# An adaLN block with attention and routed experts: the gather, the tile layouts and the late normalisations at other places, the experts' second product with 256 columns, the value projection from high and low parts

## The chip, the cores and the metric

The kernel runs on one core of a Trainium2 chip. The metric is the device time of one launch in microseconds: 3069.18 us, the median of three runs (3060.79 to 3075.42). One more execution was recorded by the hardware profiler; it took 3064.15 us.

## What is computed

The input is `x` of 16 sequences, 256 rows, 128 columns. A first block modulates a layer norm of `x`, runs a two-level filter bank with a small linear attention, and adds the result to `x`. A second block, where nearly all the time goes, runs four transformer layers on the modulated norm of that:

```python
for l in range(4):
    h = rms(x, ln1[l])
    h = attention(h, wq[l], wk[l], wv[l], wo[l])   # 16 heads of 64, 4 key/value heads, rope, causal
    x = clip(x + h, -100, 100)
    h = rms(x, ln2[l])
    logits = h @ wr[l]                              # 8 experts, the best 2 per row
    out = sum over e of comb[..., e] * (silu(h @ wg[l][e]) * (h @ wu[l][e])) @ wd[l][e]   # 128 -> 256 -> 128
    x = clip(x + out, -100, 100)
```

The result is modulated and added to the first block's output. All is in float32.

## The kernel before, in words

**Iterations.** `NIT = 64` iterations run one after the other, sequence by sequence within each layer. One Python loop for each engine writes that engine's instructions by hand, in the order in which they run; the engines meet at semaphores. In iteration `it` each engine works on the attention of `it` ("now"), the end of `it - 1` ("old": last heads, output projection, routing) and the start of `it + 1` ("coming": norm, projections, rope). Probabilities go from VectorE (`mask_and_max`) over ScalarE (`exps`), VectorE (`invert`, a reciprocal, L1762) and GpSimd (`normalise`, L1421, four per iteration) to TensorE, which turns them (`turn_probs`, L858) and weighs the values (L879, L881).

**Experts.** After eight sequences (a batch, `HB = 8`) the rows chosen for the experts lie sorted in DRAM (`rows_in`, written by GpSimd's `scatter`, L1412). They are worked off in 20 pairs of 128-row tiles, 42 half steps, laid into the eight places (0 to 7) of the following iterations: six of them at places 0, 1, 2, 3, 5, 6 in an iteration whose number modulo 8 is 0 to 5, four where it is 6, two where it is 7; in the first batch eight in an iteration. An even half step turns rows (L977) and the gated values of the pair before (L998). An odd one runs the gate product of pair `g` (`gate_and_up`, L988 to L990) and the second product of pair `g - 1` (`down`, L1012 to L1014); VectorE's part is `gate` (L1870, L1871), ScalarE's is a tanh (L1242) and `copy_y` (L1251). Every weight and operand of these products is split into a high and a low part in the format of TensorE's fast float32 products, so each product is three: high by high, high by low, low by high. SP loads rows and weights (`fetch`, `fetch_down`) and stores results (`put_back`).

**Tiles.** Which tile holds which rows of which expert is computed on VectorE by `lay_out_tiles`, some 20 tiny dependent operations (L1820 to L1859), twice per batch: a first time after six of its eight sequences, a second time after all eight. Both calls stand in `route`, near the end of an iteration, ahead of the next one's first `mask_and_max`: the first in iterations whose number modulo 8 is 6, the second where it is 0. SP waits for the tables before it fetches.

**Gather.** From layer 1 on, GpSimd's `gather` (L1386) issues four indirect DMAs that fetch a sequence's expert rows; VectorE's `combine` (L1726) adds them in the next iteration, between places 0 and 1. In most iterations the gather stands between GpSimd's `normalise(it, 0)` and `root_routed` (L1398, L1400), which makes the factor for the routed norm: ScalarE scales with it (L1204), TensorE turns the scaled rows (L947), ScalarE copies them (L1209). Later GpSimd waits for the turned halves (a DMA inside SBUF) ahead of the rope additions (L1436).

**Banks.** The eight PSUM banks are three rings: four S (scores, projections), two T, two U. The T ring is used, in the order written by `number_slots`, by turned probabilities, values, turned norms, logits, ranks and the second product `y`. TensorE waits in `t_is_free` until ScalarE has read the use two before.

**Late normalisations.** In layer 0, for the sequences still to come, `norm_statistics` and `norm_apply` (L1690 and following) run on VectorE between the steps of the attention.

**Value projection.** `project_v` (L927) multiplies the unsplit `hT`, which ScalarE writes (L1175) beside the rounded `h_hi` (L1174), by the unsplit `wv` in full float32. The weights of the query and key projections (L918 to L920) for layers 1 to 3 are split in pieces during earlier iterations and kept in DRAM.

## Time and profile before

| | |
|---|---|
| runs, median (lowest to highest) | 3069.18 us (3060.79 to 3075.42) |
| profiled execution | 3064.15 us, span 3061.9 us |
| mean granted TensorE clock | 0.927 |
| busy, TensorE / VectorE / ScalarE / GpSimd | 2572.6 / 2390.9 / 1958.0 / 1882.3 us |
| chain that ended last, by engine | PE 35%, POOL 27%, DVE 15%, ACT 10%, issue 6%, DMA 4%, SP 3% |
| `normalise` L1421 | 512 instructions, 746.4 us, idle before 182.4 us |
| rope additions L1436 | 320, 403.1 us, idle before 518.7 us |
| gather L1386 | 192, 193.5 us |
| `down` L1012, L1013, L1014 | 640 each; 172.7, 180.8, 180.9 us |

In the profile's rows PE is TensorE's products, DVE VectorE, ACT ScalarE, POOL GpSimd, SP SyncE; L and a number is a line of the kernel. A share of busy time is a mean over stages with different limits. A timeline row gives the start, the time from the first start to the last end of a merged run of equal instructions, and in square brackets how long the engine was idle before it and what released it. TensorE's products overlap, so that their pace is read from the distance of their starts.

### The profile page before, as it was taken

What the parts mean: (1) busy time and instruction counts of PE and PEld (TensorE: products, weight loads), DVE (VectorE), ACT (ScalarE), POOL (GpSimd) and SP (SyncE); (2) the same over time, 40 slices, a digit from 0 to 9 for tenths busy, and PEclk for the clock granted to TensorE, in tenths of its full rate; (3) what the DMA queues carried; (4) which work ended last, traced back from release to release, by engine and by line L of the source; (5) the groups of instructions that cost most, each with busy time, mean ns of one, the idle gap of its engine ahead of it and who ended that gap; (6) DMA issues with size and microseconds to landing.
All of it is one profiled execution on the core that took longest, in us unless ns stands there. A gap on an engine that the chain in (4) does not pass through costs nothing.

```text
span 3061.9 us, 66630 instructions
## 1 busy us (share of the span) xinstructions
PE 2572.6 (84%) x20342; PEld 2053.4 (67%) x20342; DVE 2390.9 (78%) x8455; ACT 1958.0 (64%) x6799; POOL 1882.3 (61%) x1701
## 2 busy tenths in 40 slices
PE   2268777889899988999899988999899989998872
PEld 2256555777677776777677766777677767776662
DVE  8888888888688877888778778777788878887453
ACT  2056666676677776777677766777667766776420
POOL 1146666555667777677667766666756666666334
PEclk7589999999999999999999999999999999999875
DMA  9612223565466645665466625553455524552684
GB/s 353 239 56 81 77 87 122 195 221 193 140 196 219 199 136 174 192 212 181 157 195 215 206 86 168 188 178 120 152 183 174 174 86 157 190 186 86 221 266 115
DMA packets 295871, 518.81 MB, mean 169 GB/s; under 512 B 40736, under 2 KB 166224, under 8 KB 295136
## 3 DMA queue, kind: packets, MB, share of 16 engines
q1 hardware_dynamic: 279136, 480.97, 46.8%
q0 software_dynamic: 16384, 33.59, 3.9%
q8 instruction: 168, 2.75, 0.4%
q14 instruction: 183, 1.50, 0.2%
HBM read 323.79 MB, written 106.73 MB: 141 GB/s over the span
## 4 chain that ended last, share of the span: by engine, by line
PE 35%; POOL 27%; DVE 15%; ACT 10%; issue 6%; DMA 4%; SPq 3%; POOLq 0%; DVEq 0%; ACTq 0%
POOL arena L1421 10%; PE psum L858 8%; POOL arena L1386 5%; POOL rows_in L1412 5%; PE psum L879 5%; ACT arena L1156 5%; PE psum L832 5%; DMA arena<-arena 3%; PE psum L938 2%; POOL arena L1436 2%; PE psum L881 2%; PE psum L918 1%; PE psum L998 1%; DVE arena L1735 1%; POOL arena L1400 1%
## 5 line engine op out<-in xcount | busy, mean ns | idle before, releaser
L1156 ACT ACTIVATE arena<-arena 128x128 f32<-128x128 f32 (+1 forms) x2048 | 902.3, 446 | 60.2 <-DVE arena L1756 60.2
L1421 POOL TENSOR_TENSOR arena<-arena 128x512 f32<-128x512 f32 (+1 forms) x512 | 746.4, 1477 | 182.4 <-DVE arena L1762 182.1
L1436 POOL TENSOR_TENSOR arena<-arena 128x512 f32<-128x512 f32 x320 | 403.1, 1286 | 518.7 <-DMA arena<-arena 518.5
L1165 ACT COPY arena<-psum 128x512 f32<-128x512 f32 x768 | 432.3, 589 | 380.7 <-PE psum L858 380.1
L858 PE MATMUL psum<-arena 128*128 128x128 f32 x3072 | 465.5, 288 | 117.2 <-POOL arena L1421 100.0
L832 PE MATMUL psum<-arena 64*128 64x128 f32 (+1 forms) x4096 | 472.3, 357 | 56.8 <-DVE arena L1756 43.1
L858 PEld LDWEIGHTS psum<-arena 128*128 128x128 f32 x3072 | 356.9, 147 | 216.4 <-POOL arena L1421 135.2
L1735 DVE TENSOR_TENSOR arena<-psum,arena 128x512 f32<-128x512 f32 x640 | 398.8, 682 | 90.4 <-PE psum L920 89.7
L1756 DVE CUSTOM_DVE_ANT_0 arena<-psum,arena 128x256 f32<-128x256 f32 x1024 | 430.0, 420 | 0.0
L1156 ACT ACTIVATION_READ_ACCUMULATOR arena<-arena 128x1 f32 x2048 | 390.9, 191 | 0.0
L832 PEld LDWEIGHTS psum<-arena 64*128 64x128 f32 x4096 | 302.0, 194 | 116.7 <-issue 62.0
L879 PE MATMUL psum<-arena 128*64 128x256 f32 x2048 | 343.7, 415 | 35.9 <-DVE xT_lo L1864 35.5
L1754 DVE CUSTOM_DVE_ANT_0 arena<-psum,arena 128x128 f32<-128x128 f32 x1024 | 292.4, 286 | 33.0 <-PE psum L832 32.4
L1412 POOL DMA_INDIRECT rows_in<-arena x256 | 260.6, 1018 | 81.3 <-issue 69.6
L1766 DVE COPY arena<-psum 128x512 f32<-128x512 f32 x256 | 176.7, 690 | 126.7 <-PE psum L881 126.4
L938 PE MATMUL psum<-arena 128*128 128x128 f32 x2048 | 241.1, 276 | 6.4 <-issue 6.3
L938 PEld LDWEIGHTS psum<-arena 128*128 128x128 f32 x2048 | 235.0, 193 | 10.5 <-issue 10.5
L1386 POOL DMA_INDIRECT arena<-rows_out,arena x192 | 193.5, 1008 | 52.2 <-issue 52.2
L918 PE MATMUL psum<-h_hi,wqk_hi 128*128 128x256 f32 x640 | 201.3, 315 | 26.0 <-DVE arena L1756 24.5
L881 PEld LDWEIGHTS psum<-arena 128*64 128x64 f32 x2048 | 151.3, 141 | 80.4 <-issue 8.2
L881 PE MATMUL psum<-arena 128*64 128x128 f32 x2048 | 204.2, 278 | 0.0
L920 PE MATMUL psum<-h_lo,wqk_hi 128*128 128x256 f32 x640 | 183.3, 286 | 0.0
(209 smaller groups left out, 5462.4 us busy)
## 6 DMA issues: line engine op xcount, KB each, us to landing
gu<-gu_kept SPq DMA_DIRECT2D x320, 512.0 KB
wd<-wd_kept SPq DMA_DIRECT2D x320, 256.0 KB
arena<-arena SPq DMA_DIRECT2D x128, 384.0 KB, 3.2
arena<-arena SPq DMA_DIRECT2D x128, 256.0 KB
arena<-rows_in SPq DMA_DIRECT2D x320, 64.0 KB
rows_out<-arena SPq DMA_DIRECT2D x320, 64.0 KB
rows_in<-arena SPq DMA_DIRECT2D x34, 512.0 KB, 7.2
rows_out<-arena SPq DMA_DIRECT2D x34, 512.0 KB, 13.6
```

Source lines behind the costliest of these rows:

```text
L832: return T.matmul(psum[:, s_bank(("head", it, q, i)), cols], QKT[par][r, 2 + 2 * q + i // 2, rows * P:(rows + 1) * P], QKT[par][r, q // 2, ...
L858: mm = T.transpose(psum[:, t_bank(key), j * P:(j + 1) * P], probs[:, q, head, tile * P:(tile + 1) * P], ident)
L879: return T.matmul(psum[r, bank, c0:c0 + S], v[:, 0, kv], pt[:, 0:S], start=True, stop=False, skip_group_check=True)
L881: return T.matmul(psum[r, bank, c0 + P:c0 + S], v[:, 1, kv], pt[:, S:S + P], start=False, stop=True, skip_group_check=True)
L938: mm = T.matmul(psum[:, s_bank(("out", it)), t * P:(t + 1) * P], oT[:, c, t * P:(t + 1) * P], wo[:, c, :], start=(c == 0), stop=(c == NH / ...
L1156: ins = A.activation(a, a, ACT.Exp, bias=negmax[:, q, k:k + 1], scale=-1.0, accum_out=rowsum[:, q, k:k + 1])
L1165: A.copy(turned[:, 4 * P * i:4 * P * (i + 1)], psum[:, t_bank(key), :]).then_inc(sem("t_free"), 1)
L1412: G.indirect_dma_start(rows_in[b % 2], bass.IndirectOffsetOnAxis(place_of[:, it % B * ST + t, j:j + 1], 0), z2[:, it % 2, t, :], None).the ...
L1421: ins = G.tensor_tensor(a, a, r[:, :, t:t + 1].broadcast_to([P, 4, P * (t + 1)]), ALU.mult)
L1436: G.tensor_tensor(keys_and_queries(it, u), keys_and_queries(it, u), turned_part[:, u, :], ALU.add) \
L1735: return V.tensor_tensor(dst.rearrange("p (i s) -> p i s", i=2), psum[:, s_bank(("qk", it, u)), :].rearrange("p (i s) -> p i s", i=2), tab ...
L1756: V.tensor_tensor_reduce(probs[:, q, i, P:3 * P], psum[:, s_bank(key), P:3 * P], mask, -SCALE, 3.0e38, ALU.add, ALU.min, negmax[:, q, 2 * ...
```

## The change

GpSimd's `gather` moves behind `root_routed`, `normalise(it, 1)` and the low part of a weight piece, to the place ahead of the rope additions. The first layout of tiles moves from `route` to the next iteration, ahead of place 2, and the second one likewise; both count tiles by rounding instead of by comparing. The two `norm_apply` calls move behind `copy_o` and `invert`, and behind `mask_and_max(it, 2)`. In the second product the high part of the gated values meets the high and the low weights in one product of 256 columns, with two results side by side; ScalarE copies one of them, VectorE adds the other in a new step `add_y`, and TensorE's next use of that bank and SP's storing wait for it. The value projection takes three products of split parts; `hT` goes, and the splitting of `wv` for later layers rides in the two pieces per layer that hold query and key weights.

```diff
@@ TensorE
 def t_is_free(key):
     at_least(pe, "t_free", T_AT[key] - T_RING + 1)
+    before = T_KEY.get(T_AT[key] - T_RING)
+    if before is not None and before[0] == "y":
+        pe.wait_ge(sem("y_added"), before[1] + 1)
 def project_v(it):
...
-        mm = T.matmul(psum[:, t_bank(("v", it)), t * 256:(t + 1) * 256], hT[:, t * P:(t + 1) * P], wv,
-                      start=True, stop=True)
+        T.matmul(o, h_hi[:, rows], wv_hi, start=True, stop=False)
+        T.matmul(o, h_hi[:, rows], wv_lo, start=False, stop=False)
+        mm = T.matmul(o, h_lo[:, rows], wv_hi, start=False, stop=True)
 def down(g):
...
-            T.matmul(o, hi, w_h, start=(f == 0), stop=False, skip_group_check=True)
-            T.matmul(o, hi, w_l, start=False, stop=False, skip_group_check=True)
-            mm = T.matmul(o, lo, w_h, start=False, stop=(f == 1), skip_group_check=True)
+            T.matmul(o.rearrange("p (k n) -> p k n", k=2), hi, w[:, f], start=(f == 0), stop=False,
+                     skip_group_check=True)
+            mm = T.matmul(o[:, 0:P], lo, w[:, f, 0, :], start=False, stop=(f == 1), skip_group_check=True)
@@ ScalarE
 def copy_h(it):
-    A.mul(h_hi, psum[:, t_bank(("h", it)), 0:S], ln)
-    A.mul(hT, psum[:, t_bank(("h", it)), 0:S], ln).then_inc(sem("t_free"), 1)
+    A.mul(h_hi, psum[:, t_bank(("h", it)), 0:S], ln).then_inc(sem("t_free"), 1)
 def copy_y(g):
-    A.mul(y_rows[:, g % Y_RING, :, :].rearrange("p t c -> p (t c)"), psum[:, t_bank(("y", g)), 0:2 * P], 0.5) \
-        .then_inc(sem("t_free"), 1)
+    A.mul(y_rows[:, g % Y_RING, :, :], y_parts(g)[:, :, 1, :], 0.5).then_inc(sem("t_free"), 1)
@@ VectorE
 def low_h(it):
-    V.tensor_tensor(h_lo, hT, h_hi.bitcast(F32), ALU.subtract).then_inc(sem("h_lo_ready"), 1)
+    V.scalar_tensor_tensor(h_lo, psum[:, t_bank(("h", it)), 0:S], lnw[:, 0, it // B:it // B + 1],
+                           h_hi.bitcast(F32), ALU.mult, ALU.subtract).then_inc(sem("h_lo_ready"), 1)
+def add_y(g):
+    t_was_read(dve, ("y", g))
+    y = y_rows[:, g % Y_RING, :, :]
+    V.scalar_tensor_tensor(y, y_parts(g)[:, :, 0, :], 0.5, y, ALU.mult, ALU.add) \
+        .then_inc(sem("y_added"), 1)
 def moe(b, hs):
...
-    elif m < PT:
-        gate(g)
+    else:
+        if m < PT:
+            gate(g)
+        if m > 0:
+            add_y(g - 1)
 def route(it):
...
-    if it % HB == FULL_AFTER - 1:
-        lay_out_tiles(it // HB, True)
-    if it % HB == HB - 1:
+    if it == NIT - 1:
         lay_out_tiles(it // HB, False)
 def lay_out_tiles(b, full_ones):
-    step(V.tensor_tensor(tiles_n, filled, region, ALU.subtract))
-    if full_ones:
-        step(V.tensor_scalar(tiles_n, tiles_n, 1.0 - P, None, ALU.add))
-    step(V.tensor_tensor(full, ..., ALU.is_gt))
-    step(V.tensor_reduce(tiles_n, full, AX, ALU.add))
+    first = K_FULL + NE if full_ones else K_FULL
+    step(V.scalar_tensor_tensor(tiles_n, filled, 1.0 / P, consts[:, first:first + NE], ALU.mult,
+                                ALU.subtract))
+    step(V.tensor_scalar(tiles_n, tiles_n, TO_INTEGER, TO_INTEGER, ALU.add, ALU.subtract))
@@ VectorE, the loop over iterations, between places 1 and 3
+    if old:
+        copy_o(it - 1, 3)
+    if now:
+        invert(it, 0)
     if it + 2 < B:
         norm_apply(it + 2, 1)
-    if old:
-        copy_o(it - 1, 3)
-    if now:
-        invert(it, 0)
-    if now and it + 3 < B:
-        norm_apply(it + 3, 0)
     if now:
         second_half(it)
+    if now and it % HB == HB - 1:
+        lay_out_tiles(it // HB, True)
+    if now and it > HB and it % HB == 1:
+        lay_out_tiles(it // HB - 1, False)
     place(it, 2)
...
         mask_and_max(it, 2)
         invert(it, 1)
+    if now and it + 3 < B:
+        norm_apply(it + 3, 0)
     place(it, 3)
@@ GpSimd, the loop over iterations
     if now:
         normalise(it, 0)
+    if old:
+        root_routed(it - 1)
+    if now:
+        normalise(it, 1)
+        low_piece(it)
     if B <= it + 2 < NIT and (it + 2) % HB != 0:
         gather(it + 2)
-    if old:
-        root_routed(it - 1)
-    if now:
-        normalise(it, 1)
-        low_piece(it)
     if coming:
         rope_adds(it + 1, range(N_QK1))
@@ SP
 def put_back(b, m):
...
-            t_was_read(sp, ("y", g))
+            sp.wait_ge(sem("y_added"), g + 1)
```

Left out of the diff: the buffers `wv_hi`, `wv_lo` and their first splitting (a copy on ScalarE, a subtraction on VectorE), the loads and stores of the split `wv` in DRAM, and the constants for the layout.

## Rows read from the trace of the kernel before

**Rows 1.** Windows, busy us (instructions) per engine, clock, DMA share, GB/s; one iteration each

```profile
1289.30:1330.10 40.80, 39.62 (x330) 31.87 (x329) 32.68 (x121) 31.20 (x110) 29.80 (x28) 1.00 0.64 206
1536.80:1583.50 46.70, 40.91 (x328) 32.80 (x327) 37.78 (x141) 31.21 (x109) 29.74 (x27) 0.93 0.61 193
1452.70:1496.30 43.60, 33.15 (x270) 25.89 (x269) 33.59 (x130) 26.49 (x99) 29.68 (x27) 0.88 0.29 104
1496.30:1536.80 40.50, 36.08 (x293) 28.75 (x293) 29.63 (x116) 29.07 (x105) 29.65 (x26) 0.96 0.69 223
592.60:641.80 49.20, 43.22 (x353) 35.14 (x353) 41.39 (x141) 32.95 (x113) 27.11 (x25) 1.00 0.66 209
```

**Rows 2.** Timeline of GpSimd, ordinary iteration: start, us, instruction, idle before <-releaser

```profile
1292.39 1.08 POOL L1386 DMA_INDIRECT arena<-rows_out,arena  x1 [0.17 <-issue]
...
1297.72 0.73 POOL L1400 TENSOR_TENSOR arena<-arena 128x2 f32<-128x2 f32 x1
...
1308.17 3.79 POOL L1436 TENSOR_TENSOR arena<-arena 128x512 f32<-128x512 f32 x3 [5.07 <-DMA arena<-arena]
```

**Rows 3.** Timeline of TensorE, the same iteration

```profile
1295.77 0.28 PE L1013 MATMUL psum<-wd,hh_hi 128*128 128x128 f32 x1
...
1296.88 0.28 PE L1014 MATMUL psum<-wd,hh_lo 128*128 128x128 f32 x1
...
1297.16 0.28 PE L919 MATMUL psum<-h_hi,wqk_lo 128*128 128x256 f32 x1
...
1298.36 0.28 PE L920 MATMUL psum<-h_lo,wqk_hi 128*128 128x256 f32 x1
1299.23 0.44 PE L947 MATMUL psum<-arena 128*128 128x128 f32 x2 [0.59 <-ACT arena L1204]
...
1300.32 0.66 PE L858 MATMUL psum<-arena 128*128 128x128 f32 x4 [0.22 <-ACT arena L1209]
...
1306.64 0.50 PE L988 MATMUL psum<-gu,xT_hi 128*128 128x512 f32 x1
...
1310.18 1.04 PE L858 MATMUL psum<-arena 128*128 128x128 f32 x8
...
1319.67 0.50 PE L988 MATMUL psum<-gu,xT_hi 128*128 128x512 f32 x1
...
1323.89 1.09 PE L858 MATMUL psum<-arena 128*128 128x128 f32 x8 [0.25 <-POOL arena L1421]
...
1327.91 1.13 PE L927 MATMUL psum<-arena 128*128 128x256 f32 x4
...
1329.54 1.73 PE L938 MATMUL psum<-arena 128*128 128x128 f32 x14
```

**Rows 4.** Timeline of VectorE, the same iteration

```profile
1291.82 0.48 DVE L1864 SCALAR_TENSOR_TENSOR xT_lo<-psum,arena,xT_hi 128x256 fp32r<-128x256 f32 x1 [2.98 <-ACT xT_hi L1237]
...
1309.85 0.69 DVE L1870 SCALAR_TENSOR_TENSOR arena<-arena,psum 128x512 f32<-128x512 f32 x1 [0.28 <-ACT arena L1242]
...
1311.24 2.48 DVE L1735 TENSOR_TENSOR arena<-psum,arena 128x512 f32<-128x512 f32 x4
...
1320.72 3.53 DVE L1726 SCALAR_TENSOR_TENSOR arena<-arena 128x128 f32<-128x128 f32 x4
...
1325.88 0.28 DVE L1754 CUSTOM_DVE_ANT_0 arena<-psum,arena 128x128 f32<-128x128 f32 x1
```

**Rows 5.** Timeline of VectorE in the second layout, kind 0

```profile
1564.90 0.17 DVE L1839 TENSOR_TENSOR arena<-arena 128x8 f32<-128x8 f32 x1
1565.10 1.24 DVE L1840 TENSOR_TENSOR arena<-arena 128x8 f32<-128x8 f32 x1
```

**Rows 6.** Timeline of GpSimd, kind 6

```profile
1485.69 3.07 POOL L1421 TENSOR_TENSOR arena<-arena 128x512 f32<-128x512 f32 x2 [3.04 <-DVE arena L1762]
```

**Rows 7.** Timeline of TensorE, kind 7

```profile
1506.05 0.69 PE L947 MATMUL psum<-arena 128*128 128x128 f32 x2 [2.94 <-ACT arena L1204]
```

**Rows 8.** Groups by line: count, busy us, mean ns, idle before

```profile
L1690 DVE SCALAR_TENSOR_TENSOR arena<-arena 128x128 f32<-128x128 f32 x64 | 47.5, 782 | 17.6 <-POOL arena L1369 17.6
```

More of the change, by code:

```diff
@@ L31 @@
 SCALE = HD ** -0.5
+TO_INTEGER = 1.5 * 2.0 ** 23
 NIT = L * B
@@ L250, in bass_program @@
         wqk_kept = nc.dram_tensor("wqk_kept", (L, P, 2 * QK_COLS), F32, kind="Internal").ap()
+        wv_kept = nc.dram_tensor("wv_kept", (L, P, 2 * NKV * HD), F32, kind="Internal").ap()
         before_bf = ctx.enter_context(nc.sbuf_tensor("before_bf", [P, P], BF16))
@@ L277, in bass_program @@
         wr = arena.take(L, NE)
-        wv = arena.take(NKV * HD)
         wo = arena.take(NH // 2, C)
@@ L285, in bass_program @@
         wqk_hi = take_tensor("wqk_hi", QK_COLS)
+        arena.at += -arena.at % 8
+        at_wv = arena.at
+        wv = arena.take(NKV * HD)
+        arena.at = at_wv
+        wv_lo = take_tensor("wv_lo", NKV * HD)
+        wv_hi = take_tensor("wv_hi", NKV * HD)
         shared = arena.at
@@ L292, in bass_program @@
         norm_rstd = arena.take(2, ST)
-        hT = arena.take(S)
         z = arena.take(ST, C)
@@ L319, in bass_program @@
         tiles_n = arena.take(NE)
-        full = arena.take(NE, CAP // P)
         upto = arena.take(NE, NE)
@@ L453, in bass_program @@
         S_AT, T_AT, U_AT = number_slots(half_steps, placed)
+        T_KEY = {at: key for key, at in T_AT.items()}
         S_RING, T_RING, U_RING = 4, 2, 2
@@ L486, in y_stored, with y_parts @@
                 at_least(eng, f"y_rows_out{k}", 32 * ((pairs - k + Y_RING - 1) // Y_RING))
+        def y_parts(g):
+            return psum[:, t_bank(("y", g)), :].rearrange("p (j k n) -> p j k n", j=2, k=2)
         def gate_side(g, j):
@@ L506, in bass_program @@
         QK_PIECE = QK_COLS // 2
+        assert QK_PIECE + P == 3 * FF and NKV * HD == 2 * P
         def is_expert(it):
@@ L511, in raw_loaded @@
         def raw_loaded(n):
-            return sum(48 if is_expert(it) else 16 for it in PIECES[:n])
+            return sum(48 if is_expert(it) else 32 for it in PIECES[:n])
         def pieces_stored(n):
-            return sum(64 if is_expert(it) else 32 for it in PIECES[:n])
+            return 64 * n
         @block.sync
@@ L540, in load_wv @@
             def load_wv(l):
-                load(wv, I["wv"][l], "wv_in")
+                for k, w in enumerate((wv_hi.bitcast(F32), wv_lo.bitcast(F32))):
+                    load(w, wv_kept[l][:, k * NKV * HD:(k + 1) * NKV * HD], "wv_in")
             def load_wo(l):
                 load(wo, I["wo_blocks"][l].rearrange("(c p) n -> p c n", p=P), "wo_in")
-            load_wv(0)
+            load(wv, I["wv"][0], "wv_in")
             load_wo(0)
@@ L595, in load_piece @@
                     load(w_raw[:, 0:QK_PIECE], I["wqk"][l + 1][:, c:c + QK_PIECE], "w_raw_in")
+                    c = (s - NE) * P
+                    load(w_raw[:, QK_PIECE:3 * FF], I["wv"][l + 1][:, c:c + P], "w_raw_in")
             def store_piece(it):
@@ L609, in store_piece @@
                         load(wqk_kept[l + 1][:, c:c + QK_PIECE], w[:, 0:QK_PIECE], "w_stored")
+                        c = k * NKV * HD + (s - NE) * P
+                        load(wv_kept[l + 1][:, c:c + P], w[:, QK_PIECE:3 * FF], "w_stored")
             def load_wqk(l):
@@ L923, in project_v @@
             def project_v(it):
-                pe.wait_ge(sem("wv_in"), 16 * (it // B + 1))
+                if it == 0:
+                    pe.wait_ge(sem("wv_lo_ready"), 1)
+                at_least(pe, "wv_in", 32 * (it // B) + 16)
                 t_is_free(("v", it))
                 for t in range(ST):
-                    mm = T.matmul(psum[:, t_bank(("v", it)), t * 256:(t + 1) * 256], hT[:, t * P:(t + 1) * P], wv,
-                                  start=True, stop=True)
+                    o = psum[:, t_bank(("v", it)), t * 256:(t + 1) * 256]
+                    rows = slice(t * P, (t + 1) * P)
+                    T.matmul(o, h_hi[:, rows], wv_hi, start=True, stop=False)
+                    T.matmul(o, h_hi[:, rows], wv_lo, start=False, stop=False)
+                    mm = T.matmul(o, h_lo[:, rows], wv_hi, start=False, stop=True)
                 mm.then_inc(sem("t_full"), 1)
@@ L1126, in _ @@
             A.copy(wqk_hi, wqk).then_inc(sem("wqk_hi_ready"), 1)
+            act.wait_ge(sem("wv_in"), 16)
+            A.copy(wv_hi, wv).then_inc(sem("wv_hi_ready"), 1)
             act.wait_ge(sem("qmin_ready"), 2)
@@ L1230, in round_piece @@
                     at_least(act, "w_stored", pieces_stored(n))
-                    cols = slice(0, 3 * FF if is_expert(it) else QK_PIECE)
-                    A.copy(w_hi[:, cols], w_raw[:, cols]).then_inc(sem("w_hi_ready"), 1)
+                    A.copy(w_hi, w_raw).then_inc(sem("w_hi_ready"), 1)
             def round_rows(g):
@@ L1452, in _ @@
                     normalise(it, 0)
-                if B <= it + 2 < NIT and (it + 2) % HB != 0:
-                    gather(it + 2)
                 if old:
@@ L1459, in _ @@
                     low_piece(it)
+                if B <= it + 2 < NIT and (it + 2) % HB != 0:
+                    gather(it + 2)
                 if coming:
@@ L1652, in _ @@
             V.tensor_tensor(wqk_lo, wqk, wqk_hi.bitcast(F32), ALU.subtract).then_inc(sem("wqk_lo_ready"), 1)
+            dve.wait_ge(sem("wv_hi_ready"), 1)
+            V.tensor_tensor(wv_lo, wv, wv_hi.bitcast(F32), ALU.subtract).then_inc(sem("wv_lo_ready"), 1)
             def attended(h, num, den, rd):
```

18 lines of the change are left out of this document (7 added, 11 removed).

## The prediction

> **What bounds the kernel now.** I read the windows first, one for each kind of iteration, because the kernel repeats one iteration 64 times (16 sequences in each of 4 layers) and the change acts differently in different kinds [rows 1]: an ordinary iteration, then kinds 0, 6 and 7, and one of layer 0, in the order of the rows. The windows are cut where GpSimd starts the first normalisation of an iteration. From iteration 16 on there are four kinds, by the iteration's number modulo 8. In kinds 1 to 5 ("ordinary", 30 of them) an iteration takes 40.8 us and TensorE is busy for 39.6 of them: nothing but TensorE, with small gaps, sets the time. Kind 0 (6 of them) takes 46.7 us for the same TensorE work: the second layout of tiles stands in it. Kinds 6 and 7 (6 pairs) take 43.6 and 40.5 us though they hold far fewer expert steps; TensorE is busy for 33.2 and 36.1. There other chains set the time. Layer 0 has its own kind: 49.2 us with the most expert steps.
>
> Then I read the timelines of one ordinary iteration, engine by engine, for what each TensorE gap waits for. Two gaps are behind GpSimd: 0.59 us ahead of the turning of the routed rows (L947), and 0.22 us a moment later (L858 behind L1209), both at the end of the chain gather, root, ScalarE's scaling [rows 3]. On GpSimd the four gather issues start at 1292.39 and the root ends only at 1298.45; after that GpSimd sits idle for 5.07 us in front of the rope additions, waiting for a DMA [rows 2]. A third gap is the turning of the last probabilities, which starts at 1323.89, 4.22 us after the gate product at 1319.67, because GpSimd's fourth normalisation ends then [rows 3].
>
> **The gather** moves from ahead of the root into the 5.07 us of idle time [rows 2]. Its four issues span 5.0 us (1292.39 to the root's start), so they fit if they start no later than now's normalisation and low part end, and its own cover is thin: beyond it each us delays the rope additions. Its four indirect DMAs land long before the next iteration's combine, which reads them, and no other queue is passed. What is late next is the squares on ScalarE and then ScalarE's copy of the expert rows, about where TensorE arrives anyway. I take the two gaps back: 0.8 us in an ordinary iteration, nothing less than 0.
>
> **The experts' second product** goes from 12 products of 128 columns to 4 of 256 and 4 of 128. Ten steps of the old ones take 1296.88 - 1295.77 = 1.11 us, 0.111 each; ten of the 256-column ones of L919/L920 take 1.20, 0.12 each [rows 3]. So 12 x 0.111 = 1.33 becomes 4 x 0.12 + 4 x 0.111 = 0.92: 0.41 us less of TensorE for each pair of tiles. Bounds: 0 (if a 256-column product with this weight load cost twice as much) and 0.45.
>
> But the second half of each result is now added by VectorE (add_y), and TensorE may not reuse that PSUM bank before. The two T banks alternate, so the second user after y waits. In an ordinary iteration there are three y: at places 1, 3 and 6. add_y is one scalar_tensor_tensor of 128x256 with a PSUM and an SBUF source; the trace has that form at 0.48 us (L1864) [rows 4]. It stands on VectorE behind the gate of the same half step, with ScalarE's copy done before. So I need the gate's end against TensorE's arrival:
> - Place 6: TensorE's gate product starts at 1306.64. VectorE's gate starts at 1309.85 and its successor (the rope, L1735) at 1311.24, so add_y ends at 1311.24 + 0.48 = 1311.72 [rows 4]. The user of y's bank is the second group of four of the turning that starts at 1310.18 [rows 3], at 1310.18 + 4 x 0.11 = 1310.62. It starts 1.1 us later than now, and the 0.41 saved is lost in the same wait.
> - Place 1: VectorE first runs combine (L1726, 1320.72, 3.53 us), then the gate; the next operation starts at 1325.88 [rows 4]. add_y ends at 1326.36. The user is the second group of the turning that starts at 1323.89, at 1324.33 to 1324.4. It starts 2.0 us later than now. What is queued behind that wait is the whole rest of TensorE's iteration: scores, the last value products, the output projection at 1329.54. SP waits for add_y too, ahead of storing the pair, but by its own order it comes there after two fetches, later than add_y.
> - Place 3: the next user of the bank comes after the turning of the routed rows; add_y is done by about then. The 0.41 stays.
>
> The nearest row for add_y is 0.48; its bounds are 0.3 (only the latency of a short one) and 0.7 (the gate's own 512-column operations step by 0.69).
>
> **The value projection** is now 4 passes in 1.13 us [rows 3]; six products of 256 columns, five steps of 0.12 and the last one's 0.28, are 0.88: 0.25 us less (bounds -0.1 and 0.5). ScalarE loses one scaled copy. The splitting for later layers rides in pieces that exist; the extra DMAs (12 stores, 6 loads in all) are issued by SP at places where it then waits for other engines. Nothing.
>
> Ordinary iteration: -0.8 - 0.41 (place 3) - 0.25 + 1.1 + 2.0 = +1.65 us. All of it lies on TensorE, which sets this stretch, so it counts in full. It holds for kinds 1 to 5 and 0, 36 iterations: **+59 us**.
>
> **The layouts.** The second layout leaves kind 0, which then is an ordinary one: 46.7 - 40.8 = 5.9, six times: **-35**. It goes to kind 1, into VectorE's idle time ahead of the output projection, 2.98 us [rows 4]. What does it take there? A step takes 0.20 us (1564.90 to 1565.10), and with 18 left, 3.6 us. But it starts at the same moment as a normalisation on GpSimd, as both wait for the same reciprocal. The trace shows a layout operation with two SBUF inputs at 1.24 us next to GpSimd's work, against 0.17 alone [rows 5]; combine is slowed the same way (four small operations in 3.53 us). I take two such delays, 2.1 us: 5.7 in all, 2.7 over the slot, six times: **+16** (bounds 4 and 30).
>
> On this the Trainium skill ("SBUF — State Buffer", Who interferes with whom) says that a VectorE instruction with two SBUF inputs waits for the whole of a GpSimd instruction that reads SBUF, while one with a single input does not. The rows agree in kind. By that rule the layout would lose up to the normalisation's whole 2.9 us, not 2.1, and the sum would be 5 us higher.
>
> The first layout leaves kind 6 for kind 7. In kind 6 GpSimd's fourth normalisation waits 3.04 us for VectorE's reciprocal, which stands behind the layout [rows 6]; that is the gain, as the late gather ahead of it stays. In kind 7 the turning of the routed rows waits 2.94 us for the gather's chain [rows 7]; the moved layout (5.7 us in a slot of 3) gives nearly all of that back, and the place 1 that follows costs 2 us, of which a faster clock after shorter waits (the windows show 0.88 and 0.96 granted in these kinds, 1.00 in ordinary ones [rows 1]) returns about as much. I take -3 for a pair, six pairs: **-18** (bounds -1 and -7 a pair).
>
> **Late normalisations.** In layer 0 the scale-and-shift of the next sequence moves from ahead of the output projection's addition, partly idle time for VectorE, to ahead of the rope, and the copy of the last values goes ahead of the other one. Its operations average 0.78 us (L1690), slowed as above [rows 8]; in all some 3.5. The projection starts about 1 us earlier, the rope about 1.5 later. I take +0.5 in each of 13 iterations, less the 2 us that the layouts save there: **+5** (bounds -15 and +15). Start and tail: nothing; in the tail add_y falls in waits.
>
> Sum: 59 - 35 + 16 - 18 + 5 = **+27 us**. The profiled execution took 3064.15 us (span 3061.9); the median of the runs shown is 5.0 higher. On the median: 3069.18 + 27 = **3096 us**.
>
> **Rivals.**
> - *add_y is never late.* For: ScalarE's copy of y is done early. Against: combine and the gate stand in front of it at place 1. Then an ordinary iteration gains 0.8 + 0.41 + 0.41 + 0.25 = 1.9 (the third 0.41 is lost behind the fourth normalisation): -68; a pair gains 5: -30; -68 - 35 + 16 - 30 + 5 = -112, **2957 us**. It decides from the point where combine takes under about 1.5 us instead of 3.53.
> - *Combine meets GpSimd less.* If one of its four operations fewer is held up, 0.9 us less at place 1 in 36 iterations: -32, **3064 us**, no change. If two are, or the pairs gain 7: about **3040**. For: the two engines start from the same reciprocal, and small shifts decide who comes first. Against: the start times in ordinary iterations repeat within hundredths.
> - *TensorE's clock falls in the new waits.* After 2.94 us of waiting the two turnings of L947 take 0.69 us, against 0.44 at full clock [rows 3, 7]: 2.4 became 1.2 GHz. If a 2.0 us wait does it too, the next dozen products cost about 1.5 us more, 36 times: +54, **3150 us**. Against: layer 0's kind has gaps of a similar size and shows 1.00 [rows 1].
>
> **How the numbers follow.** Within 0.5% (15 us) a measurement of this kernel can't tell a change from none. Forecast 0.42 (own range 3075 to 3125); never late 0.12; one held up less 0.20; two, or better pairs, 0.12; clock 0.14. Faster by over 0.5%: 0.12 + 0.12 = 0.24. Same: 0.20 and 0.04 of the forecast's low end: 0.24. Slower: 0.38 + 0.14 = 0.52. The range leaves out the first rival and the upper half of the last: 3038 to 3150.
>
> **What would show it.** Right: ordinary iterations of about 42.5 us; a TensorE wait of about 2 us behind add_y's line ahead of L858 at place 1 and of 1.5 at place 6; GpSimd's idle time ahead of the rope additions nearly filled; no wait at L947 behind the root; kind 0 at 42 to 43 us; the layouts with operations of about 1 us. Wrong: no TensorE wait behind add_y (first rival); a granted clock below 1 in ordinary iterations (last); kind 1 no longer than kinds 2 to 5 (the layout fits its slot).

## The result, and the profile after

The changed kernel took 3208.54 us (median of 4 runs, 3203.67 to 3213.94), the kernel before 3067.77 us beside it: ratio 1.046, 95% interval 1.0437 to 1.0483, about 141 us slower. The forecast was 3096 us, 3038 to 3150. The sign was right, the size was not: +27 forecast, +141 measured, outside the range.

The page of the changed kernel: span, busy time by engine, granted TensorE clock in 40 slices.

```profile
span 3201.5 us, 65805 instructions
PE 2582.2 (81%) x19830; PEld 2027.9 (63%) x19830; DVE 2492.0 (78%) x8592; ACT 1942.1 (61%) x6736; POOL 1876.5 (59%) x1701
PEclk6578988999899999999899999999899999999965
```

TensorE is busy for 2582.2 us, 9.6 more than before, though its products became shorter. Busy time that grows while the work shrinks points to a slower clock, and the mean granted clock went from 0.927 to 0.908. The mean is only a hint: of the changed kernel's four executions two show 0.908 (3203.67 and 3203.75 us) and two 0.921 (3213.33 and 3213.94 us). What follows is read from the profiled one.

Windows of the changed kernel, one iteration each, the columns as in [rows 1]: an ordinary iteration, kinds 0, 1, 6 and 7, one of layer 0.

```profile
1736.35:1780.05 43.70, 39.50 (x316) 30.96 (x316) 34.04 (x124) 30.96 (x109) 29.52 (x26) 0.96 0.60 197
1602.07:1646.13 44.06, 39.86 (x319) 31.28 (x318) 34.56 (x126) 31.25 (x109) 29.52 (x26) 0.96 0.63 206
924.82:973.86 49.04, 42.48 (x312) 33.28 (x311) 38.84 (x142) 31.32 (x109) 29.60 (x27) 0.90 0.55 182
2223.09:2264.68 41.59, 32.97 (x271) 25.84 (x270) 29.66 (x113) 25.63 (x97) 27.61 (x26) 0.92 0.23 80
2264.68:2311.60 46.92, 38.79 (x287) 29.27 (x287) 39.25 (x134) 28.47 (x103) 27.69 (x26) 0.89 0.55 183
700.83:751.87 51.04, 44.20 (x339) 34.86 (x338) 42.47 (x139) 32.83 (x112) 26.68 (x23) 0.93 0.62 202
```

The ordinary iteration shows 0.96 where it showed 1.00. Summed over all iterations of a kind (distance of the starts of their first normalisations, layers 1 to 3, mean before and after):

| kind | before, after | measured sum | forecast |
|---|---|---|---|
| 2 to 5 (24 iterations) | 40.9, 44.4 us | +86 us | +40 |
| 0 (6) | 46.8, 44.0 | -17 | -25 |
| 1 (6) | 41.1, 48.4 | +44 | +26 |
| 6 (6) and 7 (5) | 43.5, 40.4 and 41.1, 46.6 | +9 | -18 |
| layer 0 | 699.4, 716.2 in all | +17 | +5 |
| start and tail | | +1 | 0 |

They add up to the spans' difference, 139.6 us. Now the wait itself. TensorE's waits by releaser in the changed kernel (us in total, times, longest):

```profile
PE psum L878 <- DVE arena L1897: 141.2, 84, 2.0
PE psum L878 <- POOL arena L1444: 131.0, 89, 5.4
```

L1897 is add_y, L878 the turning of probabilities. This wait did not exist before. Where it stands, in the same ordinary iteration: VectorE's timeline at place 1 (combine, gate, add_y), then TensorE's.

```profile
1768.09 3.53 DVE L1750 SCALAR_TENSOR_TENSOR arena<-arena 128x128 f32<-128x128 f32 x4
...
1771.86 0.68 DVE L1890 SCALAR_TENSOR_TENSOR arena<-arena,psum 128x512 f32<-128x512 f32 x1
...
1773.25 0.42 DVE L1897 SCALAR_TENSOR_TENSOR arena<-psum,arena 128x256 f32<-128x256 f32 x1
```

```profile
1757.95 0.63 PE L878 MATMUL psum<-arena 128*128 128x128 f32 x4 [1.44 <-DVE arena L1897]
...
1771.27 0.66 PE L878 MATMUL psum<-arena 128*128 128x128 f32 x4 [0.67 <-POOL arena L1444]
1773.81 0.63 PE L878 MATMUL psum<-arena 128*128 128x128 f32 x4 [1.89 <-DVE arena L1897]
1774.37 1.35 PE L849 MATMUL psum<-arena 64*128 64x128 f32 x8
...
1778.84 0.39 PE L951 MATMUL psum<-wv_hi,h_hi 128*128 128x256 f32 x1
```

Combine takes 3.53 us as in [rows 4], the gate follows, add_y ends at 1773.67, and TensorE waits 1.89 us: the forecast's 2.0. At place 6 it waits 1.44 us, the forecast's 1.5 (1.1 and the 0.41 that is lost there). What was not in the sum comes behind: eight products of the scores take 1.35 us here and 0.93 at full clock (in run e10 below), and from the end of the wait to the value projection it is 1778.84 - 1773.81 = 5.03 us. Before, the same stretch took 1327.91 - 1324.33 = 3.58 [rows 3], where 1324.33 is the group's start worked out as in the prediction. So 1.45 us are lost after the wait in this iteration. Windows of that stretch (the clock is third from last):

```profile
1736.35:1771.20 34.85, 32.61 (x270) 26.13 (x269) 28.50 (x101) 26.54 (x91) 24.52 (x20) 1.00 0.56 185
1771.20:1773.80 2.60, 0.66 (x4) 0.44 (x5) 2.46 (x9) 0.59 (x1) 2.14 (x3) 1.00 0.66 211
1773.80:1777.00 3.20, 3.19 (x18) 2.05 (x20) 2.17 (x16) 0.78 (x2) 1.93 (x3) 0.64 0.87 277
1777.00:1780.00 3.00, 3.00 (x26) 2.29 (x23) 0.90 (x2) 3.00 (x15) 0.94 (x2) 0.81 0.66 234
```

Full clock up to the wait, then a mean of 0.64 and 0.81: part of these windows at 1.2 GHz, the rest at 2.4.

It is not so in every iteration. Of the 36 of kinds 0 to 5, all with a wait of 1.8 to 1.9 us for add_y at place 1, the clock falls behind the wait in 29 (4.97 to 6.40 us up to the value projection) and stays at 1.00 in seven (3.55 us). One of the seven, with the same two waits; the wait, then the stretch behind it:

```profile
2572.41 0.66 PE L878 MATMUL psum<-arena 128*128 128x128 f32 x4 [0.68 <-POOL arena L1444]
2574.96 0.63 PE L878 MATMUL psum<-arena 128*128 128x128 f32 x4 [1.90 <-DVE arena L1897]
```

```profile
2572.40:2574.97 2.57, 0.67 (x5) 0.46 (x5) 2.43 (x9) 0.59 (x1) 2.13 (x2) 1.00 0.08 26
2574.97:2578.52 3.55, 3.55 (x33) 2.31 (x33) 2.15 (x16) 2.04 (x8) 2.10 (x3) 1.00 0.31 95
```

This prices the fall within one execution: from this group to the same group of the next iteration (kinds 2 to 5) it is 42.8 us in the four cases where the clock stayed, and 44.0 or more in the 20 where it fell, 1.3 us apart. The time lost in the 36 stretches adds up to 45 us. Why the clock stayed in seven iterations with such waits is open.

### The profile page after: what moved, and what is told of

Read it like the earlier page. It is cut to its first block, busy times and chain, and to the rows that moved or that the text cites. A ratio compares the mean times of both kernels' runs of the same rounds, so it can differ in the third digit from the quotient of the medians.

```text
span 3201.5 us, 65805 instructions
## 1 busy us (share of the span) xinstructions
PE 2582.2 (81%) x19830; PEld 2027.9 (63%) x19830; DVE 2492.0 (78%) x8592; ACT 1942.1 (61%) x6736; POOL 1876.5 (59%) x1701
## 4 chain that ended last, share of the span: by engine, by line
PE 44%; DVE 26%; ACT 12%; POOL 8%; issue 4%; DMA 4%; SPq 3%; DVEq 0%; POOLq 0%; ACTq 0%
PE psum L878 10%; ACT arena L1182 8%; PE psum L849 6%; PE psum L899 6%; PE psum L963 5%; DVE arena L1750 5%; POOL arena L1444 3%; DMA arena<-arena 2%; POOL arena L1458 2%; PE psum L901 2%; DVE arena L1890 2%; PE psum L1023 2%; DVE arena L1759 2%; PE psum L938 2%; PE psum L939 1%
## 5 line engine op out<-in xcount | busy, mean ns | idle before, releaser
L1191 ACT COPY arena<-psum 128x512 f32<-128x512 f32 x768 | 439.4, 588 | 576.6 <-PE psum L878 575.9
L878 PE MATMUL psum<-arena 128*128 128x128 f32 x3072 | 503.3, 299 | 283.3 <-DVE arena L1897 141.2
L878 PEld LDWEIGHTS psum<-arena 128*128 128x128 f32 x3072 | 370.4, 152 | 408.5 <-issue 170.5
L849 PE MATMUL psum<-arena 64*128 64x128 f32 (+1 forms) x4096 | 490.5, 365 | 63.1 <-DVE arena L1797 27.4
L899 PE MATMUL psum<-arena 128*64 128x256 f32 x2048 | 364.6, 438 | 18.0 <-DVE xT_lo L1884 18.0
L963 PE MATMUL psum<-arena 128*128 128x128 f32 x2048 | 240.2, 275 | 1.8 <-issue 1.7
L963 PEld LDWEIGHTS psum<-arena 128*128 128x128 f32 x2048 | 233.7, 191 | 3.8 <-issue 2.7
L901 PEld LDWEIGHTS psum<-arena 128*64 128x64 f32 x2048 | 158.8, 149 | 92.0 <-issue 26.2
L901 PE MATMUL psum<-arena 128*64 128x128 f32 x2048 | 212.3, 287 | 0.0
L939 PE MATMUL psum<-h_hi,wqk_lo 128*128 128x256 f32 x640 | 185.8, 290 | 0.0
```

What stands on the lines that cost most here:

```text
L849: return T.matmul(psum[:, s_bank(("head", it, q, i)), cols], QKT[par][r, 2 + 2 * q + i // 2, rows * P:(rows + 1) * P], QKT[par][r, q // 2, ...
L878: mm = T.transpose(psum[:, t_bank(key), j * P:(j + 1) * P], probs[:, q, head, tile * P:(tile + 1) * P], ident)
L899: return T.matmul(psum[r, bank, c0:c0 + S], v[:, 0, kv], pt[:, 0:S], start=True, stop=False, skip_group_check=True)
L901: return T.matmul(psum[r, bank, c0 + P:c0 + S], v[:, 1, kv], pt[:, S:S + P], start=False, stop=True, skip_group_check=True)
L963: mm = T.matmul(psum[:, s_bank(("out", it)), t * P:(t + 1) * P], oT[:, c, t * P:(t + 1) * P], wo[:, c, :], start=(c == 0), stop=(c == NH / ...
L1191: A.copy(turned[:, 4 * P * i:4 * P * (i + 1)], psum[:, t_bank(key), :]).then_inc(sem("t_free"), 1)
```

## The experiments

Each of the five parts of the change was run alone on the kernel before, and the second product was taken out, its wait was shortened in two ways, and it was run without add_y. Theory 1: add_y's bank wait and the slow clock behind it are most of the loss. Theory 2: the other parts carry it.

**e1, the second product alone.** Edit: of the diff only `down`, `copy_y`, `add_y` and the waits on `y_added`.

> The kernel before with the second product's change alone (256 columns, add_y, the new bank wait); nothing of the gather, layouts, values or normalisations. Theory 1: the bank wait behind add_y at place 1, and the half clock that TensorE has after it, are most of the 139 us. Then ordinary iterations go from 40.8 to 43 to 45 us (2.0 wait, 1.5 slow clock, 0.5 to 1.1 at place 6, less 0.4 at place 3) and the time is 3160 to 3220 us. Theory 2: the change of the second product costs little (its waits were on the forecast at 1.65 us net) and the other parts, layouts and gather above all, cost the rest: 3090 to 3130 us.

3222.66 us, ratio 1.0517 (1.0491 to 1.0543): +156 us. An ordinary iteration, TensorE's timeline, then the windows up to the wait, over it and behind it:

```profile
1451.43 0.66 PE L866 MATMUL psum<-arena 128*128 128x128 f32 x4 [0.69 <-POOL arena L1427]
1453.99 0.63 PE L866 MATMUL psum<-arena 128*128 128x128 f32 x4 [1.90 <-DVE arena L1883]
```

```profile
1415.79:1451.30 35.51, 33.37 (x276) 26.81 (x274) 28.30 (x101) 26.57 (x91) 24.31 (x20) 1.00 0.53 174
1451.30:1454.30 3.00, 0.97 (x7) 0.76 (x8) 2.86 (x9) 0.59 (x1) 2.28 (x3) 1.00 0.73 223
1454.30:1457.00 2.70, 2.70 (x19) 1.68 (x19) 1.84 (x14) 1.10 (x3) 1.92 (x2) 0.72 0.91 253
1457.00:1460.00 3.00, 3.00 (x20) 2.06 (x17) 0.80 (x2) 3.00 (x16) 0.94 (x2) 0.68 0.80 288
```

The same wait and the same fall of the clock, with nothing else of the change (here the clock falls in 25 of the 36 iterations). This part alone costs more than the whole change; theory 2, as the main cause, falls.

**e2, everything but the second product.**

```diff
-  T.matmul(o.rearrange(...), hi, w[:, f], ...)   # 256 columns
-  mm = T.matmul(o[:, 0:P], lo, w[:, f, 0, :], ...)
+  T.matmul(o, hi, w_h, ...); T.matmul(o, hi, w_l, ...); mm = T.matmul(o, lo, w_h, ...)
-  add_y(g - 1)
```

> The changed kernel with the second product put back to twelve products of 128 columns (no add_y, no wait for it); gather, layouts, values and normalisations as changed. Theory 1: the loss goes with it and the gather's 0.8 us and the values' 0.25 us per iteration show: ordinary iterations of 39.7 to 40.3 us, 3000 to 3060 us in all, under the kernel before. Theory 2: the other parts carry much of the loss: over 3090 us, with kinds 1 and 7 above 45 us.

3049.91 us, ratio 0.993 (0.990 to 0.996): the loss is gone, and 17 us with it. But kinds 2 to 5 take 40.0 to 41.7 us in the mean, 40.95 over all four against 40.87 before: the 39.7 to 40.3 of theory 1 was missed, and what this kernel gains lies in kinds 0 and 6, the layouts' places.

**e3 and e4, combine behind place 1,** in the changed kernel and in the kernel before:

```diff
-  if coming and it + 1 >= B:
-      combine(it + 1)
   place(it, 1)
+  if coming and it + 1 >= B:
+      combine(it + 1)
```

> The changed kernel whose combine stands on VectorE behind place 1's gate and add_y, not ahead of them; the same work. Theory 1: add_y then ends at about 35.4 us after the first normalisation instead of 37.3, TensorE waits under 0.5 us for the bank and keeps its clock: ordinary iterations of 40 to 41 us instead of 43.9, 3060 to 3110 us in all. If the wait at place 1 is not what costs the time, it stays above 3180 us; if combine is merely late for the next one (squares, root, first normalisation), the iteration stays above 43 us with the wait moved ahead of the projection.

> Control for the run with the late combine: the kernel before, with combine moved the same way and nothing else. Theory 1: there no bank waits for VectorE at place 1, so the move changes little: 3050 to 3085 us. If the order of combine is a gain in itself (VectorE's operations then miss GpSimd's normalisation: four of 0.34 us instead of 3.5 us in all), the time falls by 20 us or more and part of what the run above gains belongs to it.

e3 took 3087.31 us, ratio 1.0055 (1.0035 to 1.0075): 121 us less than the changed kernel for one call moved. e4 took 3060.48 us, ratio 0.9981 (0.9968 to 0.9995): a move that by itself is worth some 6 us in the kernel before. VectorE and TensorE in e3:

```profile
1768.70 0.42 DVE L1897 SCALAR_TENSOR_TENSOR arena<-psum,arena 128x256 f32<-128x256 f32 x1
1769.03 1.31 DVE L1750 SCALAR_TENSOR_TENSOR arena<-arena 128x128 f32<-128x128 f32 x4
```

```profile
1769.27 0.63 PE L878 MATMUL psum<-arena 128*128 128x128 f32 x4 [0.30 <-DVE arena L1897]
```

The wait falls from 1.89 to 0.30 us, that iteration takes 41.12 us at a clock of 1.00, and the clock falls behind place 1 in none of the 36 (kinds 2 to 5 take 41.5 us in the mean, a little above the 40 to 41 expected). Combine takes 1.31 us instead of 3.53: GpSimd's normalisation has ended by then (at 1768.25; in the changed kernel's iteration it ran from 1768.26 to 1771.21). So what made add_y late was what stood ahead of it in VectorE's queue.

**e10, TensorE works in the wait.** In the changed kernel the second half of the scores goes ahead of the group that waits; add_y is as late as ever.

```diff
-  turn_probs(it - 1, 3, (0, 1))
+  turn_probs(it - 1, 3, (0,))
   scores(it, 1, (2,))
-  turn_probs(it - 1, 3, (2,))
+  turn_probs(it - 1, 3, (1, 2))
```

> The changed kernel with one order of TensorE altered: at place 1 the second half of the scores (8 products, 0.93 us) goes ahead of the group of four that waits for add_y. Theory: the half clock comes from the standing engine. The wait falls from 1.9 to about 1.0 us and the clock stays at 1.00: an ordinary iteration gains 0.9 for the work moved into the wait and 1.5 for the clock, 41.3 to 42.0 us, 3110 to 3140 us in all. Rival: the slow stretch belongs to the products or to load elsewhere and not to the wait: only 0.9 us are gained, 42.8 to 43.3 us, 3160 to 3180 us, and the granted clock is still 0.6 to 0.8 there.

3124.74 us, ratio 1.0196 (1.0171 to 1.022): 84 us less than the changed kernel. TensorE's timeline and two windows:

```profile
1770.83 0.66 PE L878 MATMUL psum<-arena 128*128 128x128 f32 x4 [0.68 <-POOL arena L1444]
1771.41 0.93 PE L849 MATMUL psum<-arena 64*128 64x128 f32 x8
1773.38 1.07 PE L878 MATMUL psum<-arena 128*128 128x128 f32 x8 [1.04 <-DVE arena L1897]
1774.77 0.65 PE L899 MATMUL psum<-arena 128*64 128x256 f32 x4 [0.33 <-ACT arena L1191]
```

```profile
1773.00:1776.00 3.00, 2.29 (x23) 1.94 (x24) 2.44 (x17) 1.96 (x9) 2.35 (x4) 1.00 0.93 288
1735.90:1777.77 41.87, 38.20 (x319) 30.63 (x319) 34.22 (x124) 30.86 (x109) 29.55 (x27) 1.00 0.63 203
```

In this iteration waits of 0.68 and 1.04 us with twelve products between them leave the clock at 1.00. Over the 36 it falls at this place in four, where the changed kernel has 29, and the time lost behind the wait adds up to 5 us instead of 45. Against the changed kernel's 43.70 us the iteration gains 1.83: 0.9 of work moved into the wait and 1.45 of clock, less a new wait of 0.33 for ScalarE's copy, make 2.0. The same products run at full clock when the wait ahead of them is short, so the loss belongs to the wait. Whether the shorter wait or the eight products more between the two waits made the difference, this run can't tell.

**e8, what the shorter products are worth.** The changed kernel without add_y and its waits; the half of each result that add_y would bring is missing.

```diff
-  before = T_KEY.get(T_AT[key] - T_RING)
-  if before is not None and before[0] == "y":
-      pe.wait_ge(sem("y_added"), before[1] + 1)
...
-  add_y(g - 1)
```

> The changed kernel without add_y and without the wait for it; the second product with 256 columns stays, and half of each result is left out of the output. It prices the products by themselves. Theory 1: the shorter products are worth 0.41 us at two or three places of an iteration and nothing is lost elsewhere: 20 to 45 us less than with twelve products (3050), so 3005 to 3030 us, ordinary iterations of 39.0 to 39.6. If the products of 256 columns cost TensorE something that I don't see, or TensorE isn't the bound once the wait is gone, it is 3045 us or more, and the whole change of the product could never have paid.

3041.12 us, ratio 0.9924 (0.9898 to 0.9949). The interval overlaps e2's (0.990 to 0.996): even free of charge, the products of 256 columns give some 9 us, which can't be told from nothing, and not the 20 to 45 expected. TensorE's waits for GpSimd's normalisations, in e8 and then in e2:

```profile
PE psum L875 <- POOL arena L1441: 170.9, 118, 5.5
```

```profile
PE psum L870 <- POOL arena L1438: 130.4, 85, 6.0
```

The products did become shorter as forecast: from the first one's start to the next group's it is 0.87 us in e8 and 1.29 in e2. 160 times 0.42 us are 67 us; 40 of them reappear as longer waits for normalisations.

**e11, add_y ahead of the gate,** with the late combine:

```diff
-  if m < PT: gate(g)
   if m > 0: add_y(g - 1)
+  if m < PT: gate(g)
```

> The changed kernel with combine behind place 1 (as in the run with the late combine, 3087 us) and add_y ahead of the gate, not behind it. Theory: at place 6 add_y then ends some 1.1 us sooner, the wait of 1.44 us there falls to 0.3 or so, ordinary iterations go from 41.1 to 40.0 to 40.6 us: 3045 to 3070 us. Rival: what is late then is the gate, later by add_y's 0.4 us and its wait for ScalarE's copy, and the fourth normalisation: 41 us or more, 3080 to 3095 us.

3078.11 us, ratio 1.0048 (1.0032 to 1.0064), between the two ranges given and not to be told from e3 (1.0035 to 1.0075). In an ordinary iteration place 6 waits 0.33 us instead of 1.44, but in others the third normalisation is late (a wait of 2.36 us for it in one of 44.0 us). So the wait at place 6 went and the time hardly moved, once the one at place 1 had gone. The profiled execution, at 3101 us, was the longest of the six.

**e5 and e9, the gather alone:** moved as in the change, and cut so that three of its DMAs stay ahead of the root and one goes behind the low part.

```diff
   if B <= it + 2 < NIT and (it + 2) % HB != 0:
-      gather(it + 2)
+      gather(it + 2, range(3))
   if old: root_routed(it - 1)
   if now: normalise(it, 1); low_piece(it)
+  if B <= it + 2 < NIT and (it + 2) % HB != 0:
+      gather(it + 2, range(3, 4))
```

> The kernel before with the gather's move alone. Theory 1 (forecast): the wait of 0.6 us at the turning of the routed rows goes and with it 0.7 to 0.8 us of an ordinary iteration, and up to 3 us of kind 7, where the same turning waited 2.94 us: 3020 to 3040 us. Rival: the gather's 5 us now stand in front of the rope additions, and their delay takes the gain back: 3060 us or more.

> The kernel before with the gather cut: three of its four indirect DMAs stay ahead of the root (they end before the root's data are there), the fourth goes behind the low part. Theory: the whole gather's move lost its gain because its DMAs then run beside the turned halves' transfer (issue to the rope additions 4.9 us instead of 3.9); with one DMA there instead of four, that latency stays at 3.9 to 4.2 us, the wait at the turning of the routed rows is gone all the same, and ordinary iterations take 39.9 to 40.3 us: 3030 to 3050 us. Rival: the later rope additions came from somewhere else (SP, the shorter iteration itself): then the latency is 4.5 us or more and the time is 3058 to 3070 us, as with the whole move.

e5: 3063.99 us, ratio 0.9989 (0.997 to 1.0007), no change. e9: 3048.57 us, ratio 0.9952 (0.9935 to 0.9969). In e5 kind 7 falls by 2.6 us and some ordinary iterations, without the wait ahead of the turning of the routed rows, take 39.9 us, but others 44 to 45. Over the whole launch that wait falls from 47 to 20 us, while those for normalisations and for `xT_lo` (L858, L879) grow from 135.5 to 172.5. The profiled execution was the longest of e5's ten (3075 us). In e9 kind 7 falls by 2.1 us, but kinds 2 to 5 take 40.7 us in the mean, not the 39.9 to 40.3 expected. SyncE's issue of the turned halves and GpSimd's timeline, in e5 (an iteration of 45.4 us), in the kernel before (40.8) and in e9 (39.9):

```profile
1936.68 1.13 SPq L700 DMA_DIRECT2D arena<-arena  x2
```

```profile
1933.01 1.10 POOL L1386 DMA_INDIRECT arena<-rows_out,arena  x1 [0.16 <-issue]
...
1942.88 3.77 POOL L1436 TENSOR_TENSOR arena<-arena 128x512 f32<-128x512 f32 x3 [4.99 <-DMA arena<-arena]
```

```profile
1720.92 1.13 SPq L700 DMA_DIRECT2D arena<-arena  x2
...
1724.96 3.79 POOL L1436 TENSOR_TENSOR arena<-arena 128x512 f32<-128x512 f32 x3 [4.58 <-DMA arena<-arena]
```

```profile
1090.11 1.11 SPq L700 DMA_DIRECT2D arena<-arena  x2
```

```profile
1088.86 1.09 POOL L1386 DMA_INDIRECT arena<-rows_out,arena  x1 [0.17 <-issue]
...
1094.35 3.78 POOL L1436 TENSOR_TENSOR arena<-arena 128x512 f32<-128x512 f32 x3 [4.40 <-DMA arena<-arena]
```

From the first issue of the halves to the rope additions that is 6.2 us in e5's iteration, 4.0 before, 4.2 in e9's. Over the 36 iterations of kinds 0 to 5, from the second issue: mean 4.92, 3.95 and 4.16 us (median 4.82, 3.72 and 3.72), with the issue itself at the same 14.8 us of the iteration in all three, and GpSimd idle for that DMA each time. The gather's four DMAs, moved, run beside the turned halves, which come 1 us later; with one there, only 0.2. The delay goes with the length of the iteration: among e5's 30 iterations of kinds 1 to 5 the 22 with under 5.5 us take 39.9 to 42.3, the eight above it 41.8 to 45.4. GpSimd's idle time ahead of the rope additions was a wait for a transfer, and the step put into it was made of transfers. On this the Trainium skill ("DMA: Bandwidth & Descriptors", Issuing engines are not separate DMA queues) says that DMAs from GpSimd and SyncE run on the same 16 engines and interleave; these runs agree, with the 1 us beside it.

**e6, the layouts alone,** in their new form and places; **e7, the normalisations alone; e13, the value projection alone.**

```diff
-  if it % HB == FULL_AFTER - 1: lay_out_tiles(it // HB, True)      # e6, in route
+  if now and it % HB == HB - 1: lay_out_tiles(it // HB, True)      # behind second_half
+  if now and it > HB and it % HB == 1: lay_out_tiles(it // HB - 1, False)
...
+  if now and it + 3 < B: norm_apply(it + 3, 0)                     # e7, behind invert(it, 1)
...
+  T.matmul(o, h_hi[:, rows], wv_hi, ...); T.matmul(o, h_hi[:, rows], wv_lo, ...)   # e13
+  mm = T.matmul(o, h_lo[:, rows], wv_hi, ...)
```

> The kernel before with the layouts' new form and new places alone. Forecast: kind 0 falls by 5.9 us and kind 6 by about 3, kind 1 rises by 2.7 and kind 7 by some: about -30 to -50 us in all, 3015 to 3040. Rival, after the result: kind 1 stood 4 us and kind 7 some 3 us over the ordinary iterations in the changed kernel; then the moves nearly cancel: 3045 to 3070 us.

> The kernel before with the two moved scale-and-shift operations of layer 0 alone. Forecast: +0.5 us in 13 iterations, +7 us: 3070 to 3080 us. After the result: layer 0 went from 699.4 to 716.2 us in the changed kernel and to 708.1 without the second product's change; if these operations do it, layer 0 alone grows by 10 to 20 us (its second and tenth iteration above all) and the time is 3076 to 3090 us; if they are innocent, 3066 us within 5.

> The kernel before with the value projection from high and low parts alone. Forecast: 0.25 us less of TensorE in each of 64 iterations, -16 us: 3045 to 3055 us, ordinary iterations of 40.5. With the other parts alone at +156, -3, -18 and +1 us and the whole at +140, it is left with about +4: if the parts add up it is 3060 to 3075 us and its 0.25 us lie in a wait that follows (the turning of the routed rows, or the last normalisation).

e6: 3049.3 us, ratio 0.9944 (0.9924 to 0.9964). Kind 0 fell by 6.0 us (forecast 5.9), kind 1 rose by 3.0 (2.7), kind 6 fell by 3.3 and kind 7 rose by 2.6: -0.7 a pair instead of -3. Layer 0 rose by 8 us where -2 was forecast. VectorE in e6's layout and GpSimd's normalisation beside it, in kind 1:

```profile
1578.40 0.65 DVE L1828 TENSOR_SCALAR arena<-arena 128x8 f32<-128x8 f32 x1
1579.08 1.82 DVE L1835 TENSOR_TENSOR arena<-arena 128x8 f32<-128x8 f32 x1
1580.93 0.17 DVE L1836 TENSOR_TENSOR arena<-arena 128x8 f32<-128x8 f32 x1
```

```profile
1577.90 2.97 POOL L1422 TENSOR_TENSOR arena<-arena 128x512 f32<-128x512 f32 x2
```

Two operations take 0.48 and 1.65 us more than the 0.17 of an undisturbed one: 2.1 us, as forecast from [rows 5]. The second ends at 1580.90, GpSimd's normalisation at 1580.87.

e7: 3067.77 us, ratio 1.0009 (0.9995 to 1.0023), no change that can be told. e13: 3051.46 us, ratio 0.9952 (0.9934 to 0.997), -15 us.

**e12 and e14, what is left when the product is left out:** layouts, late combine and the cut gather on the kernel before, with (e12) and without (e14) the value projection.

```diff
   place(it, 1)
+  if coming and it + 1 >= B: combine(it + 1)
...
+  gather(it + 2, range(3))   # and range(3, 4) behind low_piece
...
+  lay_out_tiles(...)         # as in the change, out of route
```

> A candidate: the kernel before with the layouts and the value projection as changed, combine behind place 1 and the gather cut in three and one; the second product and the normalisations stay as they were. If the parts add up: -18 for the layouts, -25 for the cut gather, -6 for combine, -0 to -16 for the values: 3005 to 3025 us. If the shorter iteration only shows the next wait (weights' DMA, the rope's halves): 3035 to 3050 us.

> The faster combination (3016 us) without the value projection's change: layouts, combine behind place 1, the gather cut in three and one. If the value projection is worth its 0.25 us once the other waits are gone, this takes 3025 to 3040 us, ordinary iterations of 40.1 instead of 39.85; if it is worth nothing or costs, 3005 to 3020 us.

e12: 3016.48 us, ratio 0.9861 (0.9815 to 0.9908), faster than both kernels. e14: 3027.54 us, 0.9881 (0.9851 to 0.9912). The intervals overlap, so what the value projection gives here can't be told. One of e12's ordinary iterations (kinds 2 to 5 take 40.6 us in the mean):

```profile
946.17:985.99 39.82, 39.37 (x332) 31.94 (x331) 30.38 (x121) 30.89 (x108) 29.61 (x27) 1.00 0.67 217
```

TensorE is busy for 39.37 of 39.82 us.

## Why the prediction was wrong, point by point

| part | forecast | alone on the chip |
|---|---|---|
| second product (2.0 + 1.1 - 0.41, 36 times) | +97 us | +156 (e1) |
| gather (0.8, 36 times) | -29 | -3 (e5) |
| layouts (-35 + 16 - 18, and layer 0) | -39 | -18 (e6) |
| late normalisations | +7 | +1 (e7) |
| value projection (0.25, 36 times) | -9 | -15 (e13) |
| sum | +27 | +121; whole change +141 |

- **The failed step: the sum put nothing for TensorE's clock behind the new wait at place 1.** The mechanism stood in the text as a rival, at 1.5 us an iteration, 54 us in all, and got 0.14. Measured: the clock fell behind that wait in 29 of 36 iterations, 1.45 us in most of their stretches, 45 us in all; an iteration was 1.3 us longer for it. The forecast's ordinary iteration of 42.5 us is close to the 42.8 of those where the clock stayed. The reason given against it was one row: layer 0's kind has gaps of a similar size at 1.00 [rows 1]. That is one iteration. Its only such wait, 2.35 us up to 641.06, did leave the clock alone; the next iteration of the kernel before has the same 2.35 us, up to 690.29, and there the clock fell. The stretches behind the two waits:

```profile
641.06:645.00 3.94, 3.94 (x36) 3.94 (x37) 3.00 (x3) 1.52 (x4) 3.73 (x4) 1.00 0.61 213
690.29:693.90 3.61, 3.60 (x18) 3.61 (x19) 2.69 (x2) 1.54 (x5) 3.61 (x4) 0.53 0.62 223
```

The clock alone is not the whole miss of 114 us: the rival's 3150 is short of 3208.54 too. The parts run alone put 26 us more on the gather and 21 on the layouts than the forecast has.

- **The wait at place 1 was right,** 1.89 against 2.0, and for the reason given: add_y behind combine and the gate. e3 and e10 show it from two sides. The wait at place 6 was right too, 1.44 us against 1.5.
- **"No other queue is passed" was wrong for the gather.** The gap of 0.59 us did go in part of the iterations, but the DMAs moved into the time of the turned halves, and 0.8 us an iteration became nothing. e9 leaves the halves nearly where they were and is 16 us faster than the kernel before, but most of that is in kind 7 (10 us in the profiled execution): there too an ordinary iteration gains only 0.2 us in the mean.
- **The saving of 0.41 us a product pair** was measured right (0.42), but not its value: e8 shows 9 us for all of them. They run into the next wait, for a normalisation.
- **Layouts:** kinds 0 and 1 came as forecast, 5.7 us of layout included (1577.33 to 1582.99 in e6). What failed is the -3 for a pair of kinds 6 and 7 (-0.7 came), and layer 0, where -2 was priced and +8 came. The second product's part of the same pairs was put at nothing too, place 1's 2 us against a faster clock; in e1 kinds 6 and 7 took 22 us more.
- **The value projection** hit by luck the size that it would have over 64 iterations (-16): its products became shorter by only 0.15 us (0.97 to 0.82 from its start to the next group's), 64 times 0.15 are 10 us, and the rest of the 15 is within the interval or came from other waits.
- **Open:** the parts alone add up to 20 us less than the whole. It is all there in e2: layouts and values alone make -33, all four parts together -17. The moved gather may cost more when the iteration is shorter; that was not run by itself. Layer 0's share (+8 from the layouts, +6 in e7's profiled execution) wasn't followed to its wait either.

## What to carry to other kernels

Whoever lets a second engine finish a result in PSUM makes the bank's next user wait for everything that stands ahead in that engine's queue: look there first, and move that (e3: one call, 121 us) before counting what the shorter products save. Price a new wait on TensorE with what its clock may do after it, as a term of the sum, and look at every iteration that has such a wait before ruling that out by one. An idle time that ends with a DMA is not free for a step that issues DMAs.

## What the runs showed of the hardware that was not expected

- Behind a wait of about 1.9 us (mostly with one of 0.4 to 0.7 just before it) TensorE's granted clock fell in 29 of the changed kernel's 36 iterations and stayed at 1.00 in seven. With 1.0 us and more products ahead of it (e10) it fell in four of 36, with 0.3 us (e3) in none. Single waits of 1.44 us at place 6 left it at 1.00 in all 36.
- Four indirect DMAs, issued by GpSimd within 5 us, went with another queue's pair of 384 KB transfers reaching its user 1 us later in the mean, and up to 6.7 us after its issue instead of up to 5.6.
- Combine's four operations of 128x128 took 1.31 us where GpSimd didn't run a normalisation and 3.53 where it did: a call of VectorE's moved by some 4 us costs 2.2 us less.
